# Attention values kept token by token, probabilities turned and mixed in 64-row products

## The chip, the cores and the metric

One Trainium2 chip, all 8 of its cores. Each core takes 16 of the 128 graphs and none talks to another. The metric is the device time of the slowest core in microseconds. Times of single instructions and waits come from one profiled execution, of its slowest core.

## The reference, cut to what is computed

Four blocks on x of 128 graphs x 64 nodes x 384 features, each with a residual. The change touches the second (L1) and the fourth (L3), which are attention with 12 heads of 32 columns within each graph of 64 nodes:

```python
h = jnp.maximum(_layernorm(x, axis=-1), 0.0)
# L1                                              # L3
q, k, v = (split_heads(h @ W + b) ...)            q, k = h @ Wq.T, h @ Wk.T ; v = h @ Wv.T + bv
scores = einsum('bhqd,bhkd->bhqk', q, k)          a = einsum('bnhd,bmhd->bhnm', q, k) * SCALE
scores = scores / sqrt(32) + beta * adj           a = a + adj
scores = where(adj > 0, scores, -9e15)
probs = softmax(scores, axis=-1)                  a = softmax(a, axis=-1)
out = einsum('bhqk,bhkd->bhqd', probs, v)         o = einsum('bhnm,bmhd->bnhd', a, v)
x = x + out                                       x = x + o @ Wo.T + bo
```

The first block (L0) and the third (L2), two layers each, are graph layers without heads, and stay as they are.

## The kernel before

A core works through six phases, one for each layer (gnn, gnn, att1, gcn, gcn, att3), and in each through four **groups** of 256 tokens. A group is two **tiles** of 128 tokens (t = 0, 1), and a tile is two graphs of 64 tokens, a = 0 in partitions 0 to 63 and a = 1 in 64 to 127. Groups are counted through: 8 to 11 are att1, 20 to 23 att3. There are thus 16 attention tiles, 8 in each of the two phases.

Every engine's program is written out by hand as a list of steps, with semaphores (named steps such as "mixed", "probs_kept") between them. The steps for group g are interleaved with the projections of the next group F = g+1 and the layer norm of X = g+2; `to_att` and `to_gcn` are the lists where the phase changes. Big projections are split in a high and a low part (fp32r) and take three products for each 128 rows: L617 (columns of q and k, 256 wide) and L620 (rows of v, 384 wide). They hardly change with this diff, and they fill most of TensorE.

The path of one attention tile:

- `project(F, 2C+t)` (L620) leaves v of the tile in a PSUM bank; `a_nat` (VectorE, L1209) adds the bias and writes it to `v_x`. The columns of v come out of the projection in an order by pairs of heads (`by_pair`): first all even heads, then all odd ones. `v_x` holds, for each graph a and pair of heads, a block of 128 rows: the 64 tokens for the even head in rows 0 to 63 and columns 0 to 31, the same tokens for the odd head in rows 64 to 127 and columns 32 to 63, zeros elsewhere, and two columns of ones (for the sums of the softmax). That takes four instructions of 64x192.
- `a_score` (TensorE, L670): the 24 score products, 32 rows each; `a_biased` (VectorE, L1239), `a_top` (L1249, mx), in att3 `a_absmax` (L1256, am); `a_shift` (GpSimd, L471), `a_exps` (ScalarE, L967), in att3 `a_sums` (VectorE) and `a_weigh` (GpSimd, L479).
- `a_turn_p` (TensorE, L685): six transposes of the whole array, one for each pair of heads, 128x128 into two banks `tp`; `a_keep_p` (ScalarE, L975) copies them to `p_T`, the first four pairs and the last two.
- `a_mix` (TensorE): for each pair and graph one product of 128 rows. att1 (L706): p_T is the stationary side, v_x streams, 66 columns; the softmax sums come along in the columns of ones. att3 (L697): v_x is stationary, p_T streams, 64 columns, and the output is turned, ready to be a stationary operand. It lands in bank `ob`.
- att1: `a_keep_o` (VectorE, L1320 and L1323) divides and writes o_n. att3: o_hi (ScalarE, L983) and o_lo (VectorE, L1315), then `a_out` (TensorE, L721), 9 products of 384 columns, whose bank is shared with the v projection: its second one has to wait until v_x was written.

In att, TensorE's order is: projections 0 to 3 (0 to 4 in att3) of F, a_turn_p(g, 0), the rest of them, a_mix(g, 0), a_turn_p(g, 1), turn_all(F), project v 0, a_mix(g, 1), a_score(F, 0), project v 1, a_out(g, 0), a_score(F, 1), a_out(g, 1). For the last group, F does not exist, and transposes of a constant (keep_warm, L782) stand between its steps. In the gcn layers, L753 and L758 (`c_mix`) are four products with 64 rows, one in each quarter of the array: L753 from rows a to columns a for both a, into one bank, L758 crosswise, into the next.

## Time and profile before

| what | us |
|---|---|
| median of 3 runs | 399.79 (398.9 to 402.45) |
| the profiled execution | 399.95 |
| span of its slowest core (core 6) | 398.2 |
| spans of the 8 cores | 394.4 to 398.2 |
| TensorE busy with products | 366.2 |
| VectorE / ScalarE / GpSimd busy | 277.5 / 174.9 / 126.3 |

Lines of the profile name line, engine, operation, the tiles written and read, and shapes as partitions x elements. "128*64" before a shape of TensorE is the part of the array, rows x columns, that a product uses. An fp32 product shows as two records, an fp32 transpose of the whole array as one. PE is TensorE, PEld its weight loads, DVE VectorE, ACT ScalarE, POOL GpSimd. A record of TensorE lasts longer than the distance to the next, since products are pipelined; what a burst costs is read from start to start.

### The profile page before, as it was taken

To read this page: it belongs to the slowest core of one execution; us is meant where nothing else is said; L and a number is where in the kernel's file an instruction comes from. 1 tells how busy PE (TensorE), PEld (TensorE's weight loads), DVE (VectorE), ACT (ScalarE), POOL (GpSimd) and SP (SyncE) were. 2 spreads that over 40 slices of the span, in tenths; PEclk is the share of its full clock that TensorE was granted. 3 is DMA by queue.
4 is the path that set the end of the run, shared out by engine and by line. 5 is a ranking of instruction groups with operands and counts; after the bars stand their busy time and mean duration, and the time that the engine had idled before them with its cause. 6 is when DMAs were issued, how large, how long until landed. Compare 5 with 4: busy or idle time off the path is not lost.

```text
span 398.2 us, 9468 instructions; the slowest of 8 cores (394.4 to 398.2 us)
## 1 busy us (share of the span) xinstructions
PE 366.2 (92%) x3734; PEld 326.9 (82%) x3734; DVE 277.5 (70%) x689; ACT 174.9 (44%) x410; POOL 126.3 (32%) x151
## 2 busy tenths in 40 slices
PE   2899999999998998986999999999989789999975
PEld 2898989999897988985978878987868679898865
DVE  1664564428767877859559767758988898968684
ACT  2337446544554364462426335415524425353321
POOL 2102212043461723332312201105335554535240
PEclk9999999999999999999899999999999989999989
DMA  6899710102022002010100210100200000101002
GB/s 176 169 194 213 223 61 2 59 2 59 3 61 59 4 2 61 2 61 9 54 2 0 62 62 3 58 0 2 61 1 2 1 2 2 41 3 40 2 2 81
DMA packets 16588, 18.90 MB, mean 47 GB/s; under 512 B 4896, under 2 KB 16544, under 8 KB 16544
## 3 DMA queue, kind: packets, MB, share of 16 engines
q1 hardware_dynamic: 16544, 18.30, 17.6%
q8 instruction: 30, 0.49, 0.5%
q14 instruction: 14, 0.11, 0.1%
HBM read 16.72 MB, written 1.57 MB: 46 GB/s over the span
## 4 chain that ended last, share of the span: by engine, by line
PE 38%; DVE 12%; issue 8%; POOL 8%; ACT 6%; DVEq 0%; POOLq 0%; ACTq 0%
PE psum L620 16%; PE psum L617 8%; DVE v_x L1209 4%; PE psum L685 3%; POOL y L463 3%; POOL y L461 3%; DVE s_sb L1239 2%; PE psum L753 2%; PE psum L721 2%; PE psum L587 2%; ACT p_T L975 1%; PE psum L736 1%; DVE am L1256 1%; POOL s_sb L471 1%; PE psum L697 1%
## 5 line engine op out<-in xcount | busy, mean ns | idle before, releaser
L620 PE MATMUL psum<-w_hi,h_hi 128*128 128x384 f32 x240 | 87.8, 366 | 0.8 <-DVE turned_or_lin L1346 0.7
L617 PE MATMUL psum<-h_hi,w_hi 128*128 128x256 f32 x288 | 85.9, 298 | 1.4 <-DVE h_lo L1120 1.4
L617 PE MATMUL psum<-h_lo,w_hi 128*128 128x256 f32 x288 | 83.3, 289 | 0.0
L617 PE MATMUL psum<-h_hi,w_lo 128*128 128x256 f32 x288 | 83.1, 289 | 0.0
L620 PE MATMUL psum<-w_lo,h_hi 128*128 128x384 f32 x240 | 81.5, 339 | 0.0
L620 PE MATMUL psum<-w_hi,h_lo 128*128 128x384 f32 x240 | 81.3, 339 | 0.0
L617 PEld LDWEIGHTS psum<-h_hi,w_hi 128*128 128x128 f32 x288 | 56.9, 198 | 8.2 <-issue 6.0
L617 PEld LDWEIGHTS psum<-h_lo,w_hi 128*128 128x128 f32 x288 | 57.1, 198 | 0.0
L617 PEld LDWEIGHTS psum<-h_hi,w_lo 128*128 128x128 f32 x288 | 57.0, 198 | 0.0
L620 PEld LDWEIGHTS psum<-w_hi,h_hi 128*128 128x128 f32 x240 | 45.5, 189 | 12.9 <-issue 7.8
L620 PEld LDWEIGHTS psum<-w_hi,h_lo 128*128 128x128 f32 x240 | 45.7, 191 | 0.0
L620 PEld LDWEIGHTS psum<-w_lo,h_hi 128*128 128x128 f32 x240 | 45.6, 190 | 0.0
L1120 DVE TENSOR_TENSOR h_lo<-h_full,h_hi 128x256 fp32r<-128x256 f32 x48 | 24.4, 529 | 26.2 <-ACT h_hi L921 15.3
L967 ACT ACTIVATE s_sb<-s_sb 128x768 f32<-128x768 f32 x15 | 12.7, 845 | 58.9 <-POOL s_sb L471 54.3
L471 POOL TENSOR_TENSOR s_sb<-s_sb,mx 128x768 f32<-128x768 f32 x14 | 20.6, 1473 | 37.9 <-DVE am L1256 23.3
L931 ACT ACTIVATE turned_or_lin<-psum 128x256 f32<-128x256 f32 x48 | 15.7, 380 | 36.5 <-PE psum L617 36.5
L1346 DVE TENSOR_TENSOR turned_or_lin<-psum,rows_all 128x384 f32<-128x384 f32 x32 | 17.7, 555 | 14.2 <-PE psum L758 10.5
L907 ACT ACTIVATE z_sb<-x_all,negb,rstd 128x384 f32<-128x384 f32 x32 | 21.0, 705 | 14.8 <-DVE negb L1105 10.3
L426 POOL TENSOR_TENSOR rstd<-ve,halfs 128x2 f32<-128x2 f32 x16 | 11.2, 698 | 50.2 <-DVE ve L1097 49.7
L1209 DVE TENSOR_TENSOR v_x<-psum,rows_all 64x192 f32<-64x192 f32 x64 | 22.7, 355 | 4.1 <-issue 1.9
L991 ACT ACTIVATE es<-psum,nms 128x64 f32<-128x64 f32 x16 | 4.9, 308 | 43.2 <-DVE nms L1396 43.2
L1138 DVE TENSOR_TENSOR w_lo<-w_raw,w_hi 128x1152 fp32r<-128x1152 f32 x16 | 22.6, 1412 | 0.5 <-ACT w_hi L897 0.4
(125 smaller groups left out, 699.4 us busy)
## 6 DMA issues: line engine op xcount, KB each, us to landing
w_raw<-w_all SPq DMA_DIRECT2D x19, 576.0 KB, 4.2
rows_all<-v_all SPq DMA_DIRECT2D x15, 192.0 KB, 8.4
out<-x_all SPq DMA_DIRECT2D x8, 192.0 KB, 1.9
x_all<-x_in SPq DMA_DIRECT2D x3, 384.0 KB, 9.5
x_all<-x_in SPq DMA_DIRECT2D x2, 192.0 KB, 3.1
adjq<-adj_q SPq DMA_DIRECT2D x1, 256.0 KB, 9.5
adjt<-adj_t SPq DMA_DIRECT2D x1, 256.0 KB, 11.2
adj_n<-adj SPq DMA_DIRECT2D x1, 256.0 KB, 6.5
```

Source lines behind the costliest of these rows:

```text
L461: nc.gpsimd.tensor_tensor(y[:, t], y[:, t], rows(g, r), ALU.mult).then_inc(sems["context_scaled"], 1)
L463: nc.gpsimd.tensor_tensor(y[:, t], y[:, t], rows(g, r + 1), ALU.add).then_inc(sems["context_affine"], 1)
L471: nc.gpsimd.tensor_tensor(s_sb[:, b], s_sb[:, b], mx[:, b].unsqueeze(2).to_broadcast([P, HEADS, S]), ALU.subtract).then_inc(sems["shifted" ...
L617: mm = nc.tensor.matmul(dst, w[:, s_, c, o * P:(o + 1) * P], h[:, c, 0:GT], start=(k == 0), stop=(k == 3 * C - 1))
L620: mm = nc.tensor.matmul(dst, h[:, c, row:row + P], w[:, s_, c], start=(k == 0), stop=(k == 3 * C - 1))
L907: nc.scalar.activation(z_sb[:, t], x_of(X, t), ACT.Identity, bias=negb[:, t:t + 1], scale=rstd[:, t:t + 1]).then_inc(sems["row_normed"], 1)
L931: nc.scalar.activation(n_T[:, c, :, :, side].rearrange("p t a k -> p (t a) k"), bank_of(F, j).rearrange("p (b k) -> p b k", k=S), ACT.Iden ...
L967: nc.scalar.activation(probs(g, t), probs(g, t), ACT.Exp).then_inc(sems["exps"], 1)
L1120: nc.vector.tensor_tensor(lo, h_full[:, X.par, c], hi.bitcast(F32), ALU.subtract).then_inc(sems["h_low"], 1)
L1138: nc.vector.tensor_tensor(w_lo[:, w_slot(n, m)], w_raw[:, k % NRAW], w_hi[:, w_slot(n, m)].bitcast(F32), ALU.subtract).then_inc(w_lo_set, 1)
L1209: ins = nc.vector.tensor_tensor(v_x[e * S:(e + 1) * S, t, a, :, e * HD:(e + 1) * HD], src[own, f].rearrange("p (i d) -> p i d", d=HD), row ...
L1346: nc.vector.tensor_tensor(lin3[m][:, t], bank_of(F, j), rows(F, m), ALU.add).then_inc(sems["rows_kept"], 1)
```

## The change

`v_x` now keeps v as the projection leaves it: a token's row in its own partition, head after head, 32 columns and a column of ones, 33 x 12. `a_nat` is one instruction of 128x384. `by_pair` is gone, the columns of v stay in the order of the heads. Probabilities are turned one head and graph at a time: 24 products of 64 rows with a 64x64 piece of the identity, graph a from rows a to columns a of the array, so that p_T holds each graph's tokens in that graph's own partitions. The copies of p_T have the same shapes as before, eight heads and four. The mix becomes 24 products of 64 rows for each tile: in att1 64 stationary columns and 33 streamed ones, the two graphs in turn; in att3 32 stationary columns and 64 streamed ones, first all heads of graph 0, then all of graph 1, with a new step half_mixed between, for which TensorE waits on itself.

```diff
-        v_x = sb("v_x", [P, T, 2, PAIRS, 2 * HD + 2])
+        v_x = sb("v_x", [P, T, HEADS, HD + 1])
-        p_T = sb("p_T", [P, PAIRS, P])
+        p_T = sb("p_T", [P, HEADS, S])
-        TP_PAIRS = (range(0, 4), range(4, PAIRS))
+        TP_HEADS = (range(0, 8), range(8, HEADS))
...
-            nc.gpsimd.memset(v_x[:], 0.0).then_inc(ones_set, 1)
-            pool.wait_ge(ones_set, 1)
-            for e in (0, 1):
-                nc.gpsimd.memset(v_x[e * S:(e + 1) * S, :, :, :, 2 * HD + e:2 * HD + e + 1], 1.0).then_inc(v_set, 1)
+            nc.gpsimd.memset(v_x[:, :, :, HD:HD + 1], 1.0).then_inc(v_set, 1)
...
-                for k, pairs in enumerate(TP_PAIRS):
+                for k, heads in enumerate(TP_HEADS):
                     pe.wait_ge(*step("probs_kept", g, 2 * t + k - 2))
-                    for i, w in enumerate(pairs):
-                        mm = nc.tensor.transpose(tp[k][:, i * P:(i + 1) * P],
-                                                 probs(g, t)[:, 2 * w:2 * w + 2].rearrange("p h k -> p (h k)"), ident)
+                    for i, h in enumerate(heads):
+                        for a in (0, 1):
+                            own = slice(a * S, (a + 1) * S)
+                            mm = nc.tensor.matmul(tp[k][own, i * S:(i + 1) * S], probs(g, t)[own, h],
+                                                  ident[own, own], start=True, stop=True, skip_group_check=True)
                     mm.then_inc(sems["probs_turned"], 1)
...
                 if g.third:
-                    for c, a, v in itertools.product(range(C), (0, 1), (0, 1)):
-                        w = 2 * c + v
-                        mm = nc.tensor.matmul(
-                            ob[v * S:(v + 1) * S, c * P + a * S:c * P + (a + 1) * S],
-                            v_x[:, t, a, w, 0:2 * HD], p_T[:, w, a * S:(a + 1) * S],
-                            start=True, stop=True, skip_group_check=True)
+                    for a, h in itertools.product((0, 1), range(HEADS)):
+                        c, j = divmod(h, HC)
+                        own = slice(a * S, (a + 1) * S)
+                        if a == 1 and h == 0:
+                            mm.then_inc(sems["half_mixed"], 1)
+                            pe.wait_ge(*step("half_mixed", g, t))
+                        mm = nc.tensor.matmul(ob[j * HD:(j + 1) * HD, c * P + a * S:c * P + (a + 1) * S],
+                                              v_x[own, t, h, 0:HD], p_T[own, h],
+                                              start=True, stop=True, skip_group_check=True)
                 else:
-                    width = 2 * HD + 2
-                    for w in range(PAIRS):
-                        for a in (0, 1):
-                            own = slice(a * S, (a + 1) * S)
-                            mm = nc.tensor.matmul(ob[own, w * width:(w + 1) * width], p_T[:, w, own],
-                                                  v_x[:, t, a, w], start=True, stop=True, skip_group_check=True)
+                    width = HD + 1
+                    for h, a in itertools.product(range(HEADS), (0, 1)):
+                        own = slice(a * S, (a + 1) * S)
+                        mm = nc.tensor.matmul(ob[own, h * width:(h + 1) * width], p_T[own, h], v_x[own, t, h],
+                                              start=True, stop=True, skip_group_check=True)
                 mm.then_inc(sems["mixed"], 1)
...
-                for a in (0, 1):
-                    for e in (0, 1):
-                        own, f = slice(a * S, (a + 1) * S), slice(e * H // 2, (e + 1) * H // 2)
-                        ins = nc.vector.tensor_tensor(
-                            v_x[e * S:(e + 1) * S, t, a, :, e * HD:(e + 1) * HD],
-                            src[own, f].rearrange("p (i d) -> p i d", d=HD),
-                            rows(F, 0)[own, f].rearrange("p (i d) -> p i d", d=HD), ALU.add)
-                ins.then_inc(sems["rows_kept"], 1)
+                nc.vector.tensor_tensor(v_x[:, t, :, 0:HD],
+                                        bank_of(F, 2 * C + t).rearrange("p (h d) -> p h d", d=HD),
+                                        rows(F, 0).rearrange("p (h d) -> p h d", d=HD),
+                                        ALU.add).then_inc(sems["rows_kept"], 1)
```

TensorE in the last phase, around the first mix of group 20, with the steps each row waits for. Before (an fp32 product is one row here, shape of the output as partitions x columns):

```order
L617 MATMUL psum<-h_hi,w_lo 128x256
L697 MATMUL psum<-p_T,v_x 64x64 [waits heads_low,rows_kept,probs_kept]
L697 MATMUL psum<-p_T,v_x 64x64 x11
L685 MATMUL psum<-mask,s_sb 128x128 [waits probs_kept,weighed,biased]
L685 MATMUL psum<-mask,s_sb 128x128 x3
L685 MATMUL psum<-mask,s_sb 128x128 [waits probs_kept]
L685 MATMUL psum<-mask,s_sb 128x128
L587 MATMUL psum<-mask,z_sb 128x128 [waits h_low,row_normed,biased]
```

And changed:

```order
L613 MATMUL psum<-h_hi,w_lo 128x256
L699 MATMUL psum<-p_T,v_x 32x64 [waits heads_low,rows_kept,probs_kept]
L699 MATMUL psum<-p_T,v_x 32x64 x11
L699 MATMUL psum<-p_T,v_x 32x64 [waits half_mixed]
L699 MATMUL psum<-p_T,v_x 32x64 x11
L683 MATMUL psum<-mask,s_sb 64x64 [waits probs_kept,weighed,biased]
L683 MATMUL psum<-mask,s_sb 64x64 x15
L683 MATMUL psum<-mask,s_sb 64x64 [waits probs_kept]
L683 MATMUL psum<-mask,s_sb 64x64 x7
L583 MATMUL psum<-mask,z_sb 128x128 [waits h_low,row_normed,biased]
```

Nothing changes its place among TensorE's steps; each burst is split finer, and one wait stands inside the mix.

VectorE in att1, the end of group 8 and the scores of group 9. Before:

```order
L1117 SCALAR_TENSOR_TENSOR h_lo<-psum,h_hi 128x256 x3
L1209 TENSOR_TENSOR v_x<-psum,rows_all 64x6x32 x4
L1320 RECIPROCAL rinv<-psum 128x12
L1323 TENSOR_TENSOR o_n<-psum,rinv 128x384
L1239 SCALAR_TENSOR_TENSOR s_sb<-psum,biasc 128x256 x3
L1249 TENSOR_REDUCE mx<-s_sb 128x12
L1209 TENSOR_TENSOR v_x<-psum,rows_all 64x6x32 x4
L1138 TENSOR_TENSOR w_lo<-w_raw,w_hi 128x1152
```

And changed:

```order
L1116 SCALAR_TENSOR_TENSOR h_lo<-psum,h_hi 128x256 x3
L1204 TENSOR_TENSOR v_x<-psum,rows_all 128x12x32
L1314 RECIPROCAL rinv<-psum 128x12
L1317 TENSOR_TENSOR o_n<-psum,rinv 128x384
L1233 SCALAR_TENSOR_TENSOR s_sb<-psum,biasc 128x256 x3
L1243 TENSOR_REDUCE mx<-s_sb 128x12
L1204 TENSOR_TENSOR v_x<-psum,rows_all 128x12x32
L1137 TENSOR_TENSOR w_lo<-w_raw,w_hi 128x1152
```

The order is the same here too; four instructions become one, twice in each group.

## Rows read from the trace of the kernel before

**Rows 1.** The page: busy engines, and the chain that ended last by line.

```profile
PE 366.2 (92%) x3734; PEld 326.9 (82%) x3734; DVE 277.5 (70%) x689; ACT 174.9 (44%) x410; POOL 126.3 (32%) x151
...
PE psum L620 16%; PE psum L617 8%; DVE v_x L1209 4%; PE psum L685 3%; POOL y L463 3%; POOL y L461 3%; DVE s_sb L1239 2%; PE psum L753 2%; PE psum L721 2%; PE psum L587 2%; ACT p_T L975 1%; PE psum L736 1%; DVE am L1256 1%; POOL s_sb L471 1%; PE psum L697 1%
```

**Rows 2.** Stretches: length, busy PE, PEld, DVE, ACT, POOL, clock, DMA.

```profile
154.00:171.00 17.00, 15.24 (x235) 14.19 (x234) 12.76 (x33) 8.46 (x18) 5.68 (x5) 1.00 0.11 34
...
329.00:348.00 19.00, 17.88 (x247) 16.83 (x247) 17.44 (x39) 8.12 (x19) 8.87 (x7) 1.00 0.06 23
```

**Rows 3.** Timeline of TensorE in att1: start, length, what, idle before.

```profile
153.99 0.82 PE L685 MATMUL psum<-mask,s_sb 128*128 128x128 f32 x6
154.56 0.36 PE L617 MATMUL psum<-h_hi,w_hi 128*128 128x256 f32 x1
...
158.65 0.92 PE L706 MATMUL psum<-v_x,p_T 128*64 128x66 f32 x24 [1.70 <-ACT p_T L975]
...
159.50 0.88 PE L685 MATMUL psum<-mask,s_sb 128*128 128x128 f32 x6
...
162.11 0.34 PE L620 MATMUL psum<-w_hi,h_lo 128*128 128x384 f32 x1
162.29 0.34 PE L620 MATMUL psum<-w_lo,h_hi 128*128 128x384 f32 x1
...
162.56 0.92 PE L706 MATMUL psum<-v_x,p_T 128*64 128x66 f32 x24
...
163.41 0.78 PE L670 MATMUL psum<-k_T,q_T 32*64 32x64 f32 x48
164.12 0.45 PE L620 MATMUL psum<-w_hi,h_hi 128*128 128x384 f32 x1
```

**Rows 4.** Timeline of TensorE, first phase and graph phase.

```profile
102.50 1.53 PE L632 MATMUL psum<-turned_or_lin,h_full 128*64 128x128 f32 x24
103.96 0.44 PE L620 MATMUL psum<-w_hi,h_hi 128*128 128x384 f32 x1
...
245.14 0.54 PE L753 MATMUL psum<-turned_or_lin,d_x 64*64 64x384 f32 x2
...
245.95 0.44 PE L620 MATMUL psum<-w_hi,h_hi 128*128 128x384 f32 x1
```

**Rows 5.** Line L706: records, ns min/median/max.

```profile
L706 PE MATMUL psum<-v_x,p_T x192: 219/222/272, 141.5 to 201.3; 128*64 128x66 f32 x192
```

**Rows 6.** Groups of VectorE by form: busy us, mean ns.

```profile
L1209 DVE TENSOR_TENSOR v_x<-psum,rows_all 64x192 f32<-64x192 f32 x64 | 22.7, 355 | 4.1 <-issue 1.9 <-PE psum L620 1.5
...
L1346 DVE TENSOR_TENSOR turned_or_lin<-psum,rows_all 128x384 f32<-128x384 f32 x32 | 17.7, 555 | 14.2 <-PE psum L758 10.5 <-PE psum L620 3.4
```

**Rows 7.** Timeline of ScalarE in att1.

```profile
157.72 0.87 ACT L975 ACTIVATE p_T<-psum 128x512 f32<-128x512 f32 x2
```

**Rows 8.** Timeline, end of att1.

```profile
180.45 1.46 DVE L1209 TENSOR_TENSOR v_x<-psum,rows_all 64x192 f32<-64x192 f32 x4
...
184.66 1.45 DVE L1209 TENSOR_TENSOR v_x<-psum,rows_all 64x192 f32<-64x192 f32 x4
...
188.74 0.92 PE L736 MATMUL psum<-h_full 128*64 128x64 f32 x24 [2.35 <-issue]
```

**Rows 9.** Timeline, start of att3.

```profile
320.39 1.45 DVE L1209 TENSOR_TENSOR v_x<-psum,rows_all 64x192 f32<-64x192 f32 x4
...
328.26 0.84 PE L685 MATMUL psum<-mask,s_sb 128*128 128x128 f32 x6 [1.73 <-POOL s_sb L479]
```

**Rows 10.** Waits in two stretches of att3, 348 to 368 and from 368: us, times, longest.

```profile
PE psum L721 <- DVE v_x L1209: 0.8, 1, 0.8
...
PE psum L721 <- DVE v_x L1209: 1.9, 1, 1.9
```

**Rows 11.** Timeline of TensorE in att3, the first mixes of groups 21 and 22.

```profile
349.83 0.92 PE L697 MATMUL psum<-p_T,v_x 128*64 128x64 f32 x24
...
369.21 0.92 PE L697 MATMUL psum<-p_T,v_x 128*64 128x64 f32 x24
```

More of the change, by code:

```diff
@@ L39 @@
 HC = P // HD
-PAIRS = HEADS // 2
 NRAW = 3
@@ L251, in graph_layers @@
                  "inverse context_shift context_normed context_scaled context_affine h_turned scores_sided wrapped "
-                 "first_sides diag_sums top").split()
+                 "first_sides diag_sums top half_mixed").split()
         sems = {n: sem(n) for n in names}
@@ L260, in graph_layers @@
         w_hi_set, w_lo_set = sem("w_hi_set"), sem("w_lo_set")
-        halfs_set, ones_set, v_set, lin_set, warm = (sem(n) for n in "halfs_set ones_set v_set lin_set warm".split())
+        halfs_set, v_set, lin_set, warm = (sem(n) for n in "halfs_set v_set lin_set warm".split())
         stored = sem("stored")
@@ L284, in steps_of @@
                 "att3": "turned_kept biased row_max row_absmax shifted exp_sums inverse sum_inverse weighed "
-                    "probs_turned probs_kept mixed heads_out heads_low out_product x_biased x_added ",
+                    "probs_turned probs_kept half_mixed mixed heads_out heads_low out_product x_biased x_added ",
             }[kind]
@@ L969, in a_keep_p @@
             def a_keep_p(g, t):
-                pairs = p_T[:].rearrange("p i q -> p (i q)")
-                for k, own in enumerate(TP_PAIRS):
+                for k, own in enumerate(TP_HEADS):
                     act.wait_ge(*step("probs_turned", g, 2 * t + k))
                     act.wait_ge(*step("mixed", g, t - 1))
-                    nc.scalar.activation(pairs[:, own[0] * P:(own[-1] + 1) * P], tp[k], ACT.Identity).then_inc(
-                        sems["probs_kept"], 1)
+                    nc.scalar.activation(p_T[:, own[0]:own[-1] + 1].rearrange("p h q -> p (h q)"), tp[k],
+                                         ACT.Identity).then_inc(sems["probs_kept"], 1)
             def a_keep_o(g, t):
@@ L1317, in a_keep_o @@
                     return
-                mixed = ob[:, 0:PAIRS * (2 * HD + 2)].rearrange("p (i n) -> p i n", i=PAIRS)
+                mixed = ob[:, 0:HEADS * (HD + 1)].rearrange("p (h n) -> p h n", h=HEADS)
                 dve.wait_ge(*step("mixed", g, t))
-                nc.vector.reciprocal(rinv[:, b].rearrange("p (i e) -> p i e", e=2), mixed[:, :, 2 * HD:]).then_inc(sems["sum_inverse"], 1)
+                nc.vector.reciprocal(rinv[:, b].unsqueeze(2), mixed[:, :, HD:]).then_inc(sems["sum_inverse"], 1)
                 dve.wait_ge(*step("sum_inverse", g, t))
@@ L1323, in a_keep_o @@
                 nc.vector.tensor_tensor(
-               o_n[:, b].rearrange("p (i e d) -> p i e d", e=2, d=HD),
-               mixed[:, :, 0:2 * HD].rearrange("p i (e d) -> p i e d", d=HD),
-               rinv[:, b].rearrange("p (i e) -> p i e", e=2).unsqueeze(3).to_broadcast([P, PAIRS, 2, HD]),
+               o_n[:, b].rearrange("p (h d) -> p h d", d=HD), mixed[:, :, 0:HD],
+               rinv[:, b].unsqueeze(2).to_broadcast([P, HEADS, HD]),
                ALU.mult).then_inc(sems["heads_out"], 1)
@@ L1552 @@
         mats += [a["L0_gnn_W_left"][l], a["L0_gnn_W_right"][l], a["L0_gnn_W_lin"][l].T]
[L1553 to L1554 removed]
+    mats += [a["L1_gnn_Wq"], a["L1_gnn_Wk"], a["L1_gnn_Wv"]]
     for l in (0, 1):
         mats += [a["L2_gnn_Wl"][l].T, a["L2_gnn_Ws"][l].T, a["L2_gnn_Wr"][l].T]
[L1557 removed]
+    mats += [a["L3_gnn_Wq"].T, a["L3_gnn_Wk"].T, a["L3_gnn_Wv"].T, a["L3_gnn_Wo"].T]
     vecs = []
@@ L1560 @@
         vecs += [a[name][0], a[name][1]]
-    vecs += [a["L1_gnn_bq"], a["L1_gnn_bk"], a["L1_gnn_bv"][by_pair]]
+    vecs += [a["L1_gnn_bq"], a["L1_gnn_bk"], a["L1_gnn_bv"]]
     for name in ("L2_gnn_bl", "L2_gnn_bs", "L2_gnn_br", "L2_gnn_ln_w", "L2_gnn_ln_b"):
         vecs += [a[name][0], a[name][1]]
-    vecs += [a["L3_gnn_bv"][by_pair], a["L3_gnn_bo"]]
+    vecs += [a["L3_gnn_bv"], a["L3_gnn_bo"]]
     shared = {
```

8 lines of the change are left out of this document (2 added, 6 removed).

## The prediction

> **What bounds the kernel now.** I read the page first: TensorE has work for 366.2 of 398.2 us, VectorE for 277.5, and the chain that ended last runs mostly through TensorE's projections, with v_x as the largest single VectorE entry [rows 1]. Then the stretches of the two attention phases, since nothing else is touched: in one group's period of the last phase TensorE is busy 17.88 of 19 us, in one of the second phase 15.24 of 17, so TensorE sets the pace there with little slack, and in the last phase VectorE has only 1.6 us of slack itself [rows 2]. So the question is what the turned and mixed tiles cost on TensorE, how much TensorE idle there is to hide it in, and how much of that idle VectorE's shorter v_x step gives back. The profiled execution took 399.95 us beside a median of 399.79 us; I work against the former and the difference is nothing.
>
> **How small products are priced.** An fp32 product is two records in the trace (12 products, 24 records). What counts is the distance from the first record of one burst to the first of the next. For a mix in the second attention phase this is 158.65 to 159.50 and 162.56 to 163.41, 0.85 us both times; for the six transposes 153.99 to 154.56, 0.57 us [rows 3]. The 12 score products of the first phase are the same form as the mix with 128 columns streamed in place of 66, and take 102.50 to 103.96, 1.46 us [rows 4]. In both, left and right half of the array work beside each other, so 24 records are 12 rounds. The difference, 0.61 us over 12 x 62 columns, is 0.82 ns for each column of a round, and 0.85 - 12 x 66 x 0.82 ns leaves 0.20 us fixed for a burst. This holds for 64-row products too: in the graph phase four of them, one in each quarter of the array, stream 384 columns in 2 rounds, which gives 0.63 + 0.20 = 0.83 us, and the row says 245.14 to 245.95, 0.81 us [rows 4]. Entering a burst of another form costs a little more: the last projection product starts at 162.29, the mix 0.27 us later, against 0.18 us between such products: 0.09 us [rows 3]. The transposes, whole-array like the projections around them, pay none of it.
>
> **Turning the probabilities (16 tiles, a_turn_p).** Six whole-array transposes of one record each become 24 products of 64 rows, 64 columns, 48 records. Only the two quarters on the diagonal are used, so this is 24 rounds of 64 columns: 24 x 64 x 0.82 ns = 1.26, + 0.20 + 0.09 = 1.55 us, against 0.57: **+0.98 us each, +15.7 us**. The bounds: the quickest stream of small records in the trace is the scores' 48 records in 163.41 to 164.12, 0.71 us, but these are spread over eight parts of the array where the new turns have two [rows 3]; that would be +0.23 with the entry. The other end is no overlap at all, 48 x 64 x 0.82 ns = 2.52 + 0.29, +2.24. I take +0.98, since the quarters on the diagonal do run beside each other in the trace: L753 is exactly such a pair, both writing one bank, and its two first records together span 0.54 us for 384 columns, which is one record's time (384 x 0.82 ns = 0.31 to stream, and a record outlasts its round by some 0.2) [rows 4].
>
> The Trainium skill, page TensorEngine Tiling (Array Packing), section Gotcha 1: PSUM Pressure, says that different row tiles cannot access the same PSUM bank at the same time. By that the new turns would be one after the other, the upper end just named, 2.24 us more for each; the L753 rows disagree with it for tiles that differ in their columns as well.
>
> **Mixing in the second phase (8 tiles, 64x66 becomes 64x33).** 24 products, again on the diagonal: 24 rounds, but of 33 columns. By streamed columns alone that is 24 x 33 x 0.82 ns + 0.20 = 0.85 us, no change. But each record has its own 64 weight columns to load, and no row shows a burst in which the load is longer than the stream. The load itself is visible where nothing hides it: the longest record of a mix lasts 272 ns against a median of 222, so 50 ns for 64 weight columns [rows 5]. If that is the floor of a round, the mix takes 24 x 50 ns + 0.20 = 1.40 us: +0.55. I take the floor, because a quarter of the array has to have its weights before its next record, and 0.027 us of streaming cannot cover 0.050: **+4.4 us**, with 0 as the lower end and, without overlap, +1.75 each as the upper.
>
> The Trainium skill, page TensorE: Matmul & The Clock Gate, section LDWEIGHTS (loading the stationary operand), gives columns / 1.2 ns for a weight load, 53 ns for 64. By that figure the mix would be 0.08 us longer still; the 50 ns of the trace agrees with it.
>
> **Mixing in the last phase (8 tiles, 64x64 becomes 32x64).** Row half 0 for all twelve heads, then a wait for half_mixed, then row half 1. Each half has four column quarters in play, 6 rounds of 64 columns: 0.32 + 0.20 = 0.52 us. The wait makes TensorE sit until its own record is through: a record lasts 222 ns [rows 5] and a round 53, so some 0.15 us. Together 1.20 us against 0.85: **+0.35 us each, +2.8 us**. If four quarters fed by the same 64 rows only go two by two, it is 12 rounds in each half and +0.96; if the wait costs nothing, +0.18.
>
> Sum on TensorE: 15.7 + 4.4 + 2.8 = **+22.9 us**.
>
> **v_x on VectorE (16 tiles).** Four instructions of 355 ns, which follow each other in 1.46 us, become one of 128x384, which takes 555 ns in the graph phases [rows 6]. 0.9 us less each time; its output now has rows of 33, which I cost at nothing since four pieces with gaps cost nothing extra before (64x192 in 355 ns). The copies of p_T keep shape and number. The zeroing of v_x at the start ran while the first inputs were still loading.
>
> **What of this lies in idle time.**
> - Second phase, groups 9 and 10: before the first mix TensorE waits 1.7 us for ScalarE's p_T [rows 3]. That copy starts at 157.72, 3.7 us after the turn that it copies [rows 3, 7]: ScalarE does the exps of the other tile before it, and these hang on the row maxima, behind VectorE's two v_x steps. The first v_x gives nothing (o_n behind it waits for the longer mix), the second 0.9. So ScalarE is 0.9 earlier, TensorE 1.5 later (a mix and a turn), and the wait is gone both times: 3.4 absorbed.
> - Into the graph phase: TensorE waits 2.35 us before L736 for the last s_sb, behind v_x at 184.66 [rows 8]. Here both v_x steps count, 1.55 us earlier together, and 0.55 of mix fits in beside: 2.1 absorbed, 0.8 of the wait stays. Small waits before the scores and the first mix give 0.6.
> - Into the last phase: before the turn at 328.26 TensorE is idle behind VectorE's chain, with both v_x steps in it one behind the other, the second at 320.39 [rows 9]. The turn starts 1.8 earlier.
> - Last phase, twice: a_out's second product waits 0.8 us for v_x to free its bank [rows 10]. It goes, 1.6 absorbed; next is TensorE itself.
> - The tail: the same wait, 1.9 us [rows 10], and then a chain of single steps. The turns and mixes there add 2.7 on TensorE, but the first ScalarE copy runs beside the second part of a turn, so a turn lengthens the chain by some 0.4, not 0.98; 0.4 + 0.4 + 0.35 - 0.9 for v_x = 0.25. Absorbed: 2.4.
>
> Together 3.4 + 2.1 + 0.6 + 1.8 + 1.6 + 2.4 = 11.9 us. Net 22.9 - 11.9 = **+11.0 us: 399.95 + 11.0 = 411 us**.
>
> **Rivals.**
> 1. The weight loads hide after all. Then second-phase mixes cost nothing and 411 - 4.4, + 0.4 that was absorbed anyway = 407 us. For it: every burst in the trace runs at its streaming rate. Against: none has a stream shorter than its load.
> 2. The waits stay. The turn is longer, the p_T copy behind it too, and the 1.7 us before each first mix and the small ones remain: 411 + 4 = 415, and to 418 if VectorE's relief gives half. Against: the copy waits for the exps, and starts 3.7 us after the turn [rows 3, 7].
> 3. Faster: small records are limited by how fast they are issued, not by the quarter they run in. At the scores' rate a turn adds 0.23 us and a mix of the second phase is 0.14 shorter: TensorE gets 16 x 0.23 - 8 x 0.14 = +2.6 us, and the v_x steps that stood before TensorE (1.7 twice, 1.55, 1.8, 0.8 twice, 0.9) give 9.3 back: 393 us. It decides for faster below 11.9 / 16 = 0.74 us more per tile; I have 1.43. For it only the scores' row.
> 4. Row halves that write one bank go one after the other: +2.24 for a turn, +1.75 for a second-phase mix, +0.96 for the others, 58 in all, less 12: 446 us. Against it is the L753 row. The rule is the one of the Trainium skill, page TensorEngine Tiling (Array Packing), Gotcha 1.
>
> **Numbers.** A measurement of this kernel tells about 1% (4 us) from no change. The forecast (408.5 to 414) 0.56, rival 1 0.14, rival 2 0.12, rival 3 0.07, rival 4 0.04, and 0.07 for something between 1 and 3, which ends within 1%. Faster by over 1%: 0.06 (most of rival 3). Within 1%, 395.8 to 403.8: 0.09. Slower: 0.85. The range 404.5 to 418 takes in forecast, rivals 1 and 2 and leaves out about 0.17.
>
> **What the changed profile would show.** A turn of 48 records from its first to the next burst in 1.45 to 1.5 us, beside 0.71 in rival 3 and 2.5 or more in rival 4. A second-phase mix in 1.4 (0.85 in rival 1). A last-phase mix in two pieces, 1.2 together. v_x in one instruction near 0.56. No wait of TensorE for p_T in groups 9 and 10 (rival 2: still over 1 us), about 0.8 before L736, none before the second a_out. A period of the last phase up from 19.4 us [rows 11] to about 21.3. The prediction fails if a round on two quarters is not the 53 ns of a round on two halves; each 10 ns off is 0.24 us a turn, 4 us in all.

## The result, and the profile after

The changed kernel takes **411.19 us** (median of 4 runs, 410.26 to 411.79) beside 400.76 us of the kernel before on the same chip: ratio 1.026, with a 95% interval of 1.020 to 1.032. The prediction was 411.0. Ratios and their intervals, here and below, leave out the few executions that were several per cent longer with one die at a lower clock (one of four of run 1, two of ten of run 3, and three of the kernel before beside the runs).

The page of its slowest core, core 1, starts so, busy us with their share and number:

```profile
PE 382.5 (93%) x4790; PEld 340.2 (83%) x4790; DVE 265.4 (65%) x641; ACT 176.2 (43%) x410; POOL 124.4 (30%) x149
```

TensorE has 16.3 us more to do than in [rows 1], VectorE 12.1 less. Core 1 came some 3 us late to its first attention tile (140.2 us against 134.7 to 137.6 on the others), long before any changed burst, so the rows below are of core 6 (404.8 us), as before. Where it matters, the other cores are named too. TensorE in att1, the first tiles of group 9 and then the second mix: start, length, what.

```profile
153.24 1.61 PE L683 MATMUL psum<-mask,s_sb 64*64 64x64 f32 x48
154.78 0.39 PE L613 MATMUL psum<-h_hi,w_hi 128*128 128x256 f32 x1
...
156.92 0.28 PE L613 MATMUL psum<-h_hi,w_lo 128*128 128x256 f32 x1
157.21 1.59 PE L706 MATMUL psum<-v_x,p_T 64*64 64x33 f32 x48
158.63 1.59 PE L683 MATMUL psum<-mask,s_sb 64*64 64x64 f32 x48
160.15 0.88 PE L583 MATMUL psum<-mask,z_sb 128*128 128x128 f32 x6
...
162.53 1.59 PE L706 MATMUL psum<-v_x,p_T 64*64 64x33 f32 x48
164.04 0.78 PE L666 MATMUL psum<-k_T,q_T 32*64 32x64 f32 x48
```

Read from start to start, as in [rows 3]: a turn between projections takes 1.54 us (153.24 to 154.78) in place of 0.57, one behind a mix 1.52 (158.63 to 160.15). There the old turn, which began at 159.50, took 0.71:

```profile
160.21 0.82 PE L587 MATMUL psum<-mask,z_sb 128*128 128x128 f32 x6
```

A mix takes 1.42 us (157.21 to 158.63) or 1.51 (162.53 to 164.04) in place of 0.85. The idle 1.70 us before the first mix is gone: L613 runs up to it. The last phase, groups 21 and 22:

```profile
350.47 1.61 PE L683 MATMUL psum<-mask,s_sb 64*64 64x64 f32 x48
352.01 0.39 PE L613 MATMUL psum<-h_hi,w_hi 128*128 128x256 f32 x1
...
353.28 1.17 PE L699 MATMUL psum<-p_T,v_x 64*32 64x64 f32 x48
354.38 1.61 PE L683 MATMUL psum<-mask,s_sb 64*64 64x64 f32 x48
...
374.14 1.17 PE L699 MATMUL psum<-p_T,v_x 64*32 64x64 f32 x48
```

A mix takes 1.10 us there, and the period from mix to mix is 20.86 us where it was 19.38 [rows 11]. Two rows of the waits (total, times, longest), and v_x and w_lo by form (busy us, mean ns):

```profile
PEld psum L699 <- PE psum L699: 2.0, 8, 0.2
PE psum L721 <- DVE v_x L1204: 0.9, 1, 0.9
```

```profile
L1204 DVE TENSOR_TENSOR v_x<-psum,rows_all 128x384 f32<-128x384 f32 x16 | 8.8, 552 | 6.2 <-PE psum L616 4.3 <-issue 1.8
...
L1137 DVE TENSOR_TENSOR w_lo<-w_raw,w_hi 128x1152 fp32r<-128x1152 f32 x16 | 25.6, 1601 | 0.2 <-ACT w_hi L897 0.2
```

The wait for half_mixed costs 0.25 us in each of 8 mixes. v_x takes 552 ns, and of the waits for it in [rows 10] one of 0.9 us is left. The last row was not foreseen: w_lo (the low part of the next weights), which the diff does not touch, takes 1601 ns on average, where it took 1412. Here is why, in the timeline at the end of att1 (the stretch of [rows 8]):

```profile
185.37 0.55 DVE L1204 TENSOR_TENSOR v_x<-psum,rows_all 128x384 f32<-128x384 f32 x1
185.53 1.48 POOL L467 TENSOR_TENSOR s_sb<-s_sb,mx 128x768 f32<-128x768 f32 x1 [0.90 <-DVE mx L1243]
185.83 2.38 DVE L1137 TENSOR_TENSOR w_lo<-w_raw,w_hi 128x1152 fp32r<-128x1152 f32 x1
188.14 1.07 DVE L1233 SCALAR_TENSOR_TENSOR s_sb<-psum,biasc 128x256 f32<-128x256 f32 x3
189.31 0.92 PE L736 MATMUL psum<-h_full 128*64 128x64 f32 x24 [1.75 <-issue]
```

The same two instructions in the kernel before:

```profile
184.83 1.48 POOL L471 TENSOR_TENSOR s_sb<-s_sb,mx 128x768 f32<-128x768 f32 x1 [0.92 <-DVE mx L1249]
...
186.15 1.37 DVE L1138 TENSOR_TENSOR w_lo<-w_raw,w_hi 128x1152 fp32r<-128x1152 f32 x1
```

Before, w_lo started 1.32 us into GpSimd's shift of the first tile, when that was nearly through, since four v_x instructions lay between. Now one of 0.55 us does, w_lo starts 0.30 us into the shift and lasts 1.0 us longer. This happens in groups 8, 9 and 10, and takes back much of what the short v_x won at L736 (the scores of the graph phase): 1.75 us of wait are left there.

Where the time went, as medians over the 8 cores of the stretches between the marks (each turn and each mix): att1's marks hold +0.57 for each mix ahead of a turn, +0.84 to +0.89 from a second turn to its mix, -0.7 twice at the first mixes of groups 9 and 10 (a longer turn less the wait that was there), -0.72 up to L736, -1.35 from there to the turn of group 11, -1.58 up to the turn of group 20, -0.65 twice in the last phase. The tail, from the second scores of group 23 to the end, takes 21.0 to 21.1 us on every core; before it took 19.7 to 19.9 on seven cores and 20.8 on core 6, whose clock fell in it. So on the median core the tail is 1.3 us longer, and core 6 alone, with 0.3, would hide that. By these marks the median cores of the two profiled executions are 9.0 us apart, less than the 10.4 of the medians above.

### The profile page after: what moved, and what is told of

Read it like the earlier page. It is cut to its first block, busy times and chain, and to the rows that moved or that the text cites. A ratio compares the mean times of both kernels' runs of the same rounds, so it can differ in the third digit from the quotient of the medians.

```text
span 410.0 us, 11530 instructions; the slowest of 8 cores (404.5 to 410.0 us)
## 1 busy us (share of the span) xinstructions
PE 382.5 (93%) x4790; PEld 340.2 (83%) x4790; DVE 265.4 (65%) x641; ACT 176.2 (43%) x410; POOL 124.4 (30%) x149
## 3 DMA queue, kind: packets, MB, share of 16 engines
HBM read 16.72 MB, written 1.57 MB: 45 GB/s over the span
## 4 chain that ended last, share of the span: by engine, by line
PE 51%; DVE 6%; POOL 6%; issue 5%; ACT 3%; DVEq 0%; POOLq 0%; ACTq 0%
PE psum L616 19%; PE psum L613 10%; PE psum L683 6%; PE psum L706 3%; PE psum L721 2%; PE psum L583 2%; POOL y L459 2%; PE psum L699 2%; PE psum L666 2%; POOL y L457 2%; PE psum L753 2%; PE psum L736 1%; DVE s_sb L1233 1%; ACT z_sb L907 1%; PE psum L782 1%
## 5 line engine op out<-in xcount | busy, mean ns | idle before, releaser
L613 PE MATMUL psum<-h_hi,w_hi 128*128 128x256 f32 x288 | 84.3, 293 | 1.6 <-DVE h_lo L1119 1.6
L613 PE MATMUL psum<-h_lo,w_hi 128*128 128x256 f32 x288 | 81.7, 284 | 0.0
L613 PE MATMUL psum<-h_hi,w_lo 128*128 128x256 f32 x288 | 81.7, 284 | 0.0
L613 PEld LDWEIGHTS psum<-h_hi,w_hi 128*128 128x128 f32 x288 | 55.3, 192 | 8.6 <-issue 6.0
L613 PEld LDWEIGHTS psum<-h_hi,w_lo 128*128 128x128 f32 x288 | 55.4, 192 | 0.0
L613 PEld LDWEIGHTS psum<-h_lo,w_hi 128*128 128x128 f32 x288 | 55.4, 192 | 0.0
L683 PE MATMUL psum<-mask,s_sb 64*64 64x64 f32 x720 | 24.6, 222 | 2.2 <-POOL s_sb L475 2.2
L1137 DVE TENSOR_TENSOR w_lo<-w_raw,w_hi 128x1152 fp32r<-128x1152 f32 x16 | 25.6, 1601 | 0.2 <-ACT w_hi L897 0.2
L683 PEld LDWEIGHTS psum<-mask,s_sb 64*64 64x64 f32 x720 | 22.6, 137 | 3.7 <-issue 2.5
## 6 DMA issues: line engine op xcount, KB each, us to landing
x_all<-x_in SPq DMA_DIRECT2D x3, 384.0 KB, 11.5
adjt<-adj_t SPq DMA_DIRECT2D x1, 256.0 KB, 11.8
```

The costliest lines, as they stand in the source:

```text
L613: mm = nc.tensor.matmul(dst, w[:, s_, c, o * P:(o + 1) * P], h[:, c, 0:GT], start=(k == 0), stop=(k == 3 * C - 1))
L683: mm = nc.tensor.matmul(tp[k][own, i * S:(i + 1) * S], probs(g, t)[own, h], ident[own, own], start=True, stop=True, skip_group_check=True)
L1137: nc.vector.tensor_tensor(w_lo[:, w_slot(n, m)], w_raw[:, k % NRAW], w_hi[:, w_slot(n, m)].bitcast(F32), ALU.subtract).then_inc(w_lo_set, 1)
```

## The experiments

**1. How much v_x alone is worth.** In the kernel before:

```diff
-                src = bank_of(F, 2 * C + t)
-                for a in (0, 1):
-                    for e in (0, 1):
...
-                ins.then_inc(sems["rows_kept"], 1)
+                nc.vector.tensor_tensor(v_x[:, t, 0, :, 0:2 * HD],
+                                        bank_of(F, 2 * C + t).rearrange("p (i d) -> p i d", d=2 * HD),
+                                        rows(F, 0).rearrange("p (i d) -> p i d", d=2 * HD),
+                                        ALU.add).then_inc(sems["rows_kept"], 1)
```

> The kernel before with one edit: v is written to v_x in one instruction of 128x384 into the first block of each pair, so both attention layers compute with misplaced values; turns and mixes keep their form. It shows what VectorE's part of the change is worth alone. My theory (the step stands before TensorE in several waits): the waits before the first mixes of groups 9 and 10 (1.7 each), before L736, at the start of the last phase (1.8), before a_out (0.8 twice) and in the tail (0.9) shrink, together about 8 to 9 us less, 391 to 392 beside 400. In the trace of the changed kernel w_lo takes 2.38 us in place of 1.37 since GpSimd's shift is running when it starts; that should show here too and cost up to 1 us. Rival (TensorE has the work, VectorE's part is off the path): no change, 400.

Measured: 393.71 us, ratio 0.981 (0.972 to 0.990). The single instruction is worth about 7 us where TensorE's bursts don't change. That is 2 short of what was expected: here too w_lo takes 1599 ns on average, and these waits are left on core 6:

```profile
PE psum L706 <- ACT p_T L975: 2.1, 2, 1.1
PE psum L736 <- issue: 2.0, 1, 2.0
```

**2. The changed kernel with v_x in four instructions.** The single instruction of the change is cut in the four pieces of before, 64x192 each, values in their natural places.

> The changed kernel with VectorE's part undone: v_x in the new layout, written in four instructions of 64x192 again. All is computed as in the changed kernel. My theory: the start of the last phase 1.8 later, L736 1.6 later less the 1.0 of w_lo that no longer collides, the second a_out 0.8 later twice, tail 0.9, groups 9 and 10 0.3 each: +5.5 us, about 416.5 beside 411. Rival (TensorE alone sets the time): 411.

Measured: 416.68 us, ratio 1.041 (1.035 to 1.048), 5.5 us over the changed kernel, as expected. w_lo is back at 1464 ns on average: in groups 8 to 10 it now starts 1.12 us into the shift and takes 1.57. TensorE waits 1.86 us before L736, against 1.75 with the single instruction, so at this place the short v_x brought the changed kernel only 0.1 us.

**3. The changed kernel with the old turn.**

```diff
-                    for i, h in enumerate(heads):
-                        for a in (0, 1):
-                            own = slice(a * S, (a + 1) * S)
-                            mm = nc.tensor.matmul(tp[k][own, i * S:(i + 1) * S], probs(g, t)[own, h],
-                                                  ident[own, own], start=True, stop=True, skip_group_check=True)
+                    for i, h in enumerate(heads[::2]):
+                        mm = nc.tensor.transpose(tp[k][:, i * P:(i + 1) * P],
+                                                 probs(g, t)[:, h:h + 2].rearrange("p h k -> p (h k)"), ident)
```

> The changed kernel with the turns alone undone: six whole-array transposes for each tile, of one record each, whose result lands in p_T in the order of pairs, so that the mixes work on misplaced probabilities. A turn is 0.9 to 1.0 us shorter, 15 us in 16 tiles. My theory: not all of it comes back, because in groups 9 and 10 the copy of p_T (behind w_lo and the exps) is ready only just in time before the first mix, and in the tail a turn counts with 0.4; 11.5 us less, about 399.5. Rival (each TensorE microsecond counts): 396.

Measured: 397.71 us, ratio 0.993 (0.989 to 0.997), 13.5 us under the changed kernel, between the 11.5 and the 15 of the two theories. So the split turn costs more than the whole loss. The wait for p_T ahead of the first mixes comes back, here on core 6:

```profile
151.11 0.82 PE L681 MATMUL psum<-mask,s_sb 128*128 128x128 f32 x6
...
155.13 1.59 PE L704 MATMUL psum<-v_x,p_T 64*64 64x33 f32 x48 [1.06 <-ACT p_T L972]
```

**4. Bursts by themselves.** At the end of the changed kernel's TensorE program, bursts of 24 products (48 records) on constant data, of different shape and place, between whole-array transposes.

> The changed kernel with bursts of 24 fp32 products (48 records) behind its last step, for their prices; its own time is of no interest. From start to start of the next burst. Streamed columns at 64 weight columns, two quarters on the diagonal: 64 columns 1.54 us as in the kernel. If the weight load is the floor of a round: 16, 33 and 48 columns all cost 1.4 us or so, 96 2.2, 128 2.8. If only streaming counts: 16 columns 0.55, 33 0.9, 48 1.2. With 32 weight columns instead of 64, 33 streamed columns fall to about 0.9 by the floor theory and stay by the other. All in one quarter: 2.8 us at 64 columns; two quarters under each other in two banks 1.54; four quarters 0.9; four 64x32 pieces side by side 0.9; 128-row products on the two halves with 33 columns 1.4 by the floor theory, 0.9 by the other, with 66 columns 1.6.

From core 6, each burst with the row of the separator behind it. In order: on the diagonal with 64, then 16, then 33 streamed columns; 128 columns; with 32 weight columns and 33 streamed; all in one quarter; two quarters above each other in two banks; all four quarters:

```profile
409.18 1.61 PE L888 MATMUL psum<-x_all,mask 64*64 64x64 f32 x48
410.72 0.66 PE L893 MATMUL psum<-mask 128*128 128x128 f32 x4
...
412.02 1.57 PE L888 MATMUL psum<-x_all,mask 64*64 64x16 f32 x48
413.53 0.65 PE L893 MATMUL psum<-mask 128*128 128x128 f32 x4
...
414.83 1.59 PE L888 MATMUL psum<-x_all,mask 64*64 64x33 f32 x48
416.35 0.66 PE L893 MATMUL psum<-mask 128*128 128x128 f32 x4
...
423.92 2.84 PE L888 MATMUL psum<-x_all,mask 64*64 64x128 f32 x48
426.69 0.66 PE L893 MATMUL psum<-mask 128*128 128x128 f32 x4
...
427.99 0.95 PE L888 MATMUL psum<-x_all,mask 64*32 64x33 f32 x48
428.87 0.66 PE L893 MATMUL psum<-mask 128*128 128x128 f32 x4
...
432.93 3.01 PE L888 MATMUL psum<-x_all,mask 64*64 64x64 f32 x48
435.87 0.66 PE L893 MATMUL psum<-mask 128*128 128x128 f32 x4
...
437.17 1.61 PE L888 MATMUL psum<-x_all,mask 64*64 64x64 f32 x48
438.72 0.66 PE L893 MATMUL psum<-mask 128*128 128x128 f32 x4
...
440.02 0.93 PE L888 MATMUL psum<-x_all,mask 64*64 64x64 f32 x48
440.88 0.66 PE L893 MATMUL psum<-mask 128*128 128x128 f32 x4
```

With 64 weight columns the burst takes 1.54, 1.51 and 1.52 us for 64, 16 and 33 streamed columns: up to 64 the stream hardly matters. At 128 columns it is 2.77, and with only 32 weight columns and the same 33 streamed it falls to 0.88. So the number of weight columns sets the shortest round here, and less the 0.20 us of a burst it is (1.51 - 0.20) / 24 = 55 ns for 64 of them, 0.1 us for the burst above what was expected. One quarter alone takes 2.94, the diagonal pair 1.54, two above each other 1.55, four 0.86. So the prices of the forecast hold, and rivals 1, 3 and 4 fall: no hidden loads, no common rate of issue for small records, no taking turns on the diagonal. The same run also had 24 products of 128 rows on the two halves, with 66 columns: 1.55 us (447.11 to 448.66 on core 6). With these shapes a product of 64 rows costs what one of 128 rows does, and the new layout has twice as many.

The price of a load is also by the Trainium skill, page TensorE: Matmul & The Clock Gate, section LDWEIGHTS (loading the stationary operand): columns / 1.2 ns, 53 ns for 64; the trace agrees with 55. The Trainium skill, page TensorEngine Tiling (Array Packing), section Gotcha 1: PSUM Pressure, says that different row tiles cannot access one bank at the same time. The diagonal pair writes one bank, and 1.54 us beside 2.94 shows it side by side: the measurement decides for tiles that lie in different columns. Two row tiles on the same columns of one bank were not tried.

**5 and 6. w_lo out of the way.** In both kernels, in the list of VectorE for attention:

```diff
                 a_soft(F, 0)
                 a_nat(F, 1)
-                split_w_lo(g.i)
                 a_add_x(g, 0)
                 a_soft(F, 1)
+                split_w_lo(g.i)
                 a_add_x(g, 1)
```

> The kernel before with one step of VectorE moved: the low part of the next weights (w_lo, 1.4 us) stands behind the masking and maxima of the second tile (s_sb) instead of ahead of them, in the groups of both attention phases. Theory A: in both kernels it is w_lo, not v_x, that makes TensorE wait at the change from attention to graph layers (2.35 us before, 1.75 after) and it holds up the second softmax of every group: the wait at that change falls by the 1.4 us of w_lo to about 1.0, the waits of the second turns ahead of them (1.7 us each in the last phase) fall too: 396 to 398 us, ratio 0.990 to 0.996. Theory B (rival): w_lo only changes places with something as long, the additions of x or the next v_x come later by as much: within 1 us of before, ratio 0.998 to 1.002.

> The changed kernel with the same step of VectorE (w_lo) moved behind the s_sb of the second tile. Theory A: the step took 2.4 us there in three groups since it ran at the same time as GpSimd's shift of the first tile, and this ate about 1.0 us of what the short v_x had won at the change to the graph layers: w_lo is back at 1.4 us, the wait of TensorE there falls from 1.75 to under 0.5 us, and the time is 408.5 to 410 us, ratio to before 1.019 to 1.024. Theory B (rival): TensorE's own bursts are what is left, and nothing but them decides: 411, ratio 1.025 to 1.028.

Measured: 397.86 us, ratio 0.997 (0.993 to 1.000), for the kernel before, and 408.62, 1.022 (1.017 to 1.027), for the changed one. In the changed one the wait at L736 is gone and the stretch up to it is 1.81 us shorter; the time is 2.6 shorter, though the intervals of the two ratios overlap. This run moves all of w_lo off that chain, its own 1.35 us and the 1.0 of the collision together, so it does not price the collision alone. Of the kernel before, the same stretch is 1.41 shorter as expected, but the first mixes of groups 9 and 10 come only 0.36 earlier each, and the wait ahead of the last phase's first turn did not fall, as had been expected too. The likely reason for the first is the same collision, the other way round (core 6, group 9):

```profile
152.30 1.35 DVE L1138 TENSOR_TENSOR w_lo<-w_raw,w_hi 128x1152 fp32r<-128x1152 f32 x1
152.46 2.52 POOL L471 TENSOR_TENSOR s_sb<-s_sb,mx 128x768 f32<-128x768 f32 x1 [2.00 <-DVE mx L1249]
```

Now w_lo starts 0.16 us ahead of the shift of the second tile, and it is the shift that takes 2.52 us.

**7 and 8. The old bursts with the short step on VectorE.** VectorE writes the values in one instruction of 128x384 to a buffer apart (lin_r, which the graph layers use), and ScalarE spreads them over the pairs' blocks; the mix waits for that step in place of rows_kept. Run 8 also has the w_lo of runs 5 and 6.

```diff
-                for a in (0, 1):
-                    for e in (0, 1):
...
-                ins.then_inc(sems["rows_kept"], 1)
+                nc.vector.tensor_tensor(v_n[:, t], bank_of(F, 2 * C + t), rows(F, 0), ALU.add).then_inc(
+                    sems["rows_kept"], 1)
...
+            def a_spread(F, t):
+                act.wait_ge(*step("rows_kept", F, t))
+                act.wait_ge(*step("mixed", F + -1, t))
+                for a in (0, 1):
+                    for e in (0, 1):
+                        own, f = slice(a * S, (a + 1) * S), slice(e * H // 2, (e + 1) * H // 2)
+                        ins = nc.scalar.activation(
+                            v_x[e * S:(e + 1) * S, t, a, :, e * HD:(e + 1) * HD],
+                            v_n[own, t, f].rearrange("p (i d) -> p i d", d=HD), ACT.Identity)
+                ins.then_inc(sems["v_spread"], 1)
```

> The kernel before, all of its bursts kept (six whole-array transposes, 12 products of 128 rows with values by pairs), but VectorE writes the values in one instruction of 128x384 to a buffer of their own (0.55 us in place of 4 x 0.355) and ScalarE, busy for 44% of the span, copies them from there to the pairs' blocks in four instructions of 64x192 before its next exponentials, long before the mix that reads them. Theory A: the time of the change was lost in TensorE's bursts alone, and what the single instruction gains needs no natural layout: as in the run that wrote the values in one instruction, 393 to 396 us, ratio 0.983 to 0.990. Theory B (rival): the four copies cost ScalarE about 0.35 us each, 1.4 us for each tile, in front of the exponentials and the copies of p_T on which TensorE waits, and give it all back: 399 to 403, ratio 0.998 to 1.008.

> The run before it (values by one instruction of VectorE, spread by ScalarE) with w_lo moved behind the second s_sb as well. Theory A: the two gains are on one wait only at the change of phase and otherwise add up: 391 to 394 us, ratio 0.978 to 0.985. Theory B (rival): both shorten the same chain of VectorE and what is left is TensorE's own time: as the run before it, within 1 us of it.

Measured: 393.25 us, ratio 0.984 (0.977 to 0.991), and **387.22 us, ratio 0.969 (0.963 to 0.975)**. Run 7 is as expected. Run 8 is 4 us better than its own forecast of 391, and outside both of its theories: what the two steps bring is more than their sum. In each of them alone something collides on the way to TensorE: in run 5 the shift takes 2.52 us, in run 7 w_lo takes 2.39. From the turn to the first mix of groups 9 and 10 takes 4.67 us before, 4.31 with w_lo late, 4.03 with the spread and 2.89 with both; up to the scores of the graph phase 9.03, 7.62, 7.88 and 5.85. Part of the surplus is the clock ahead of the last phase's first mix (last section). In run 8 the shift still takes 2.52 us, but no wait is left in front of the first mix and of L736 (core 6):

```profile
149.71 2.52 POOL L472 TENSOR_TENSOR s_sb<-s_sb,mx 128x768 f32<-128x768 f32 x1 [0.99 <-DVE mx L1262]
...
154.74 0.92 PE L707 MATMUL psum<-v_x,p_T 128*64 128x66 f32 x24
...
179.72 0.92 PE L737 MATMUL psum<-h_full 128*64 128x64 f32 x24
```

**9 and 10. Is it the collision?** w_lo of groups 8 and 9 goes behind the row statistics of x, which only read one operand, in the kernel of run 5 and in that of run 8:

```diff
                 stats_of(X)
+                if later(g.i - 1):
+                    split_w_lo(g.i - 1)
                 a_sums(g, 1)
```

> As the run that moved w_lo behind the second s_sb in the kernel before, but in groups 8 and 9 it goes one step further, behind the row statistics of x. In that run w_lo started 0.16 us before GpSimd's shift of the second tile, and the shift took 2.52 us in place of 1.48, which left only 0.37 us of the gain at the first mixes of groups 9 and 10. Theory A: the two instructions exclude each other, the later one stands until the first is through; with the statistics between them the shift is back at 1.48 us in these groups, their first mixes come 1.0 us earlier each: 2.0 us less than that run, about 396, ratio 0.990 to 0.993. Theory B (rival): it is the memory of ScalarE's or the transfers' side that slows the shift, whatever VectorE does: shift still 2.5, no difference from that run within 1 us (0.995 to 0.999).

> The fastest kernel so far (values by one instruction, spread by ScalarE, w_lo behind the second s_sb) with w_lo behind the row statistics in groups 8 and 9. The shift of the second tile takes 2.52 us there too, but TensorE no longer waits ahead of the first mixes. Theory A: shift back at 1.48, time the same within 1 us, ratio 0.967 to 0.971, as the wait is already gone and TensorE's own steps are what is left. Theory B (rival): the chain over the shift still holds a later step up, 1 to 2 us faster, ratio 0.963 to 0.966.

Measured: 395.68 us, ratio 0.991 (0.989 to 0.994), and 386.58, 0.969 (0.966 to 0.971). Run 9, core 6, group 9:

```profile
150.57 1.48 POOL L471 TENSOR_TENSOR s_sb<-s_sb,mx 128x768 f32<-128x768 f32 x1 [2.00 <-DVE mx L1253]
...
151.99 1.34 DVE L1142 TENSOR_TENSOR w_lo<-w_raw,w_hi 128x1152 fp32r<-128x1152 f32 x1
```

Both instructions are short again, and from the turn to the first mix takes 3.27 us where run 5 had 4.31: 1.04 us twice, and 2.2 in the time. So it was w_lo beside the shift, and not the memory traffic of other engines. Run 10 has the short shift too and gains nothing more that can be measured, as that wait was already gone.

## Why the prediction was right, point by point

- **Turn.** The forecast of 1.55 us held 0.09 for the entry, which lies ahead of the first record (153.03 to 153.24 in place of 0.12 us). So what stands beside the 1.54 is 1.46: a round takes 56 ns, not 52.5, and run 4 suggests that here too it is the load of 64 weight columns that limits it. Between projections a turn costs +0.97, with 0.12 for entry and exit around it 1.09; behind a mix +0.88, since there the old turn paid for the change of form (0.71 beside 0.57) and the new one does not. Over 16 tiles that is 15.8 us, forecast 15.7. Run 3 confirms it as the main term, 13.5 us of the time.
- **Mix of the second phase.** 1.42 and 1.51 beside 1.40: the load of the weights is the floor, as run 4 shows. About 4.9 us in place of 4.4.
- **Mix of the last phase.** 1.10 us beside 1.20; the wait inside it is 0.25 us (2.0 in 8 in the waits row, I had 0.15), and the 0.85 us beside it are 12 rounds of 54 ns with the fixed 0.20 us once, where I had charged that for each half. 2.0 us in place of 2.8. What would be left without that wait was not tried.
- **The sum on TensorE** is thus 22.7 us, forecast 22.9.
- **v_x on VectorE.** 0.552 us beside 0.555. Runs 1 and 2 put it at 7.0 and 5.5 us of the time.
- **The idle time ahead of the first mixes.** Gone as forecast: the stretch holds a turn that is 0.97 longer and is 0.70 shorter, so 1.67 us are absorbed, twice, 3.3 in place of 3.4. The small waits before scores and the first mix gave 1.5 in place of 0.6.
- **Into the graph phase: this step was wrong.** The sum took 2.1 of the 2.35 us of wait as absorbed, which would leave 0.25 (the 0.8 that the prediction names beside it leaves out the mix, so the two don't fit each other). 1.75 stayed, 0.6 was absorbed, 1.5 too little, mostly because w_lo ran into the shift for 1.0. I had counted each VectorE step at its own length and shifted those behind it; the length of w_lo depends on what GpSimd does beside it. The same happens in the groups before, where TensorE's longer turn hid it: with the short turn, in run 1, 1.1 us of wait are left there.
- **A gain that I had not counted** stands against this: behind the wait at L736 the projections of the kernel before ran at a lower clock on six cores, those of the changed one did not (last section). It is worth 1.35 us on the median core.
- **Into the last phase** the stretch is 1.58 us shorter though it holds a mix that is 0.67 longer, so 2.2 us are absorbed, forecast 1.8. The wait of 1.73 in [rows 9] was no good guide: core 6 ran at half clock up to 323.3 us and came late to that turn; the other seven cores wait 2.87 there.
- **In the last phase** the second a_out gave 1.6 as forecast. The period there grew by 1.48 us; the forecast of 21.3 us was 0.4 too high, by the mix and the turn behind it.
- **The tail: wrong as well.** I had put turns, mixes and v_x together at +0.25 us; on the median core it is +1.3, so of some 2.5 on TensorE only 1.2 are absorbed, where the forecast had 2.4 of 2.7. From the first turn there to its mix the time grows by 0.95 us, all of the turn, where I had said 0.4.

The medians are 10.4 us apart, so of 22.7 some 12 us came back, and the forecast was 11.9 from waits alone. Added up place by place it is 3.3 + 1.5 + 0.6 + 2.2 + 1.6 + 1.2, and 1.35 of the clock: 11.8. The direction and the main terms were right for the reason given: what TensorE's bursts cost, and that about half of it lies in idle time. That the number agrees to 0.2 us is luck: 1.5 and 1.2 us too much were counted at L736 and in the tail, and 0.9, 0.4 and 1.35 were missing elsewhere. The pieces themselves fit the profiled executions only to 2 us, since the median cores of those are 9.0 apart. Rival 2, the waits that stay, had the right doubt at one place, with a mechanism it did not name; on its 411 + 4 it was wrong, since ahead of the first mixes nothing stayed.

## What to carry to other kernels

Price a burst of small products by its rounds, and a round by the longer of streamed columns (0.82 ns each here) and weight columns (55 ns for 64). Cutting 128-row products in 64-row ones doubles the rounds; halving the streamed columns with it does not pay for that where 64 weight columns already take as long. When a step on VectorE gets shorter, look at which instruction of two inputs slides under which GpSimd instruction behind it. And ask whether the gain of a change needs all of it: here the one instruction was worth 7 us, the bursts of the layout that went with it cost 17.5 (411.19 less the 393.71 of run 1), and an engine that is idle half of the time could do the spreading.

## What the runs showed of the hardware

**Two instructions of VectorE and GpSimd hold each other up.** A 128x1152 instruction of two SBUF operands (1.35 us alone) that starts 0.30 us after GpSimd's 128x768 one takes 2.38; the GpSimd one (1.48 alone) that starts 0.16 us after it takes 2.52. Each time the later one is longer by the rest of the earlier one less some 0.15 us: a rest of 1.18 gives +1.03, one of 1.19 gives +1.04, and in run 2, where w_lo starts 1.12 us into the shift, a rest of 0.36 gives +0.22. Run 9, which separates them in groups 9 and 10, has both at their own length. The Trainium skill, page SBUF — State Buffer, section Who interferes with whom, says that a VectorE instruction with two SBUF inputs contends with a GpSimd one that reads SBUF, and that the order of issue decides who blocks; the trace agrees with both, in either order.

**The clock.** Stretches of core 6, columns as in [rows 2], the clock third from last; first the kernel before, then the changed one:

```profile
186.00:188.00 2.00, 0.39 (x3) 0.07 (x1) 1.94 (x4) 0.84 (x1) 0.30 (x1) 1.00 0.00 0
188.00:190.00 2.00, 1.26 (x26) 1.23 (x27) 1.97 (x4) 0.00 (x0) 0.30 (x1) 1.00 0.62 164
190.00:192.00 2.00, 2.00 (x9) 2.00 (x8) 1.97 (x5) 0.80 (x2) 1.17 (x1) 0.55 0.35 131
```

```profile
326.00:328.00 2.00, 0.00 (x0) 0.00 (x0) 1.93 (x7) 1.39 (x3) 1.79 (x3) 1.00 0.00 0
328.00:330.00 2.00, 1.90 (x39) 1.93 (x41) 1.93 (x6) 0.06 (x1) 1.38 (x2) 0.59 0.04 8
```

The longer stretch of the changed kernel over its own L736, at 189.31:

```profile
186.00:196.00 10.00, 8.26 (x104) 7.58 (x104) 8.15 (x16) 4.59 (x12) 4.10 (x5) 1.00 0.21 61
```

In the kernel before TensorE stands 2.35 us ahead of L736, and then runs for 3.4 us at a granted clock of 0.50, the 1.2 GHz level, on 6 of 8 cores. These take 5.45 to 5.66 us from L736 to the next turn, the two cores at full clock 4.11: the fall costs about 1.5 us. In the changed kernel TensorE waits 1.75 us, the clock is 1.00 there on all 8 cores, and the stretch takes 4.2. Ahead of the first turn of the last phase, where TensorE waits 2.2 us, the clock falls on 5 of 8 cores; in the kernel before it falls on all 8 around that turn, on seven of them after a wait of 2.87 us. In run 8, where the waits are shorter, it is 1.00 at L736 on all cores and falls on one of 8 ahead of the last phase's first turn, core 1, in the second of two stops of 1.13 and 0.85 us close together. This is part of why that run gained more than its waits.

So a wait of two microseconds can cost another one and a half behind it. Over the profiled executions, the clock fell behind L736 on none of 40 cores where the wait was under 1 us (runs 5, 6, 8, 9 and 10), and on 19 of 48 where it was 1.74 to 2.38 us (both kernels and runs 1, 2, 3 and 7). Within these the wait alone does not decide: with 1.74 us it fell on none of 8 cores in the changed kernel and on two of 8 in run 3. What decides was not tried.
